# Second-layer attention: the causal cut moves from a masked score to a GpSimd select behind the exponential

## The chip, the cores and the metric

The kernel runs on one core of one Trainium2 chip. The metric is the device time in microseconds of one execution, from launch to end; the median over the runs is the kernel's time.

## The reference

The computation is two layers over an input of 8 sequences of 512 tokens with 128 features. The first layer (a gated state scan and a routed mixture of experts) is not touched by the change. The second layer multiplies a single-head attention by a gate; the gate comes from a block with its own causal attention over 16 heads and a mixture of experts. The change lies in the attention over 16 heads:

```python
q = jnp.concatenate([q_nope, _rope(q_rope)], axis=-1)
k = jnp.concatenate([kv, _rope(k_rope)], axis=-1)
v = jnp.concatenate([kv, jnp.zeros_like(k_rope)], axis=-1)
att = jnp.einsum('bhqd,bhkd->bhqk', q, k) / jnp.sqrt(jnp.float32(D))
mask = jnp.tril(jnp.ones((t, t), dtype=bool))
att = jnp.where(mask, att, jnp.float32(-jnp.inf))
att = jax.nn.softmax(att, axis=-1)
y = jnp.einsum('bhqk,bhkd->bhqd', att, v)
```

## The kernel before

All of it is written by hand: each engine has its own block of code, with semaphores between them, and an engine runs its instructions in the order in which its block issues them. The second layer (`layer1`) walks through *slots*. There are 24 slots for each of the 8 sequences, 192 in all, with some slots ahead and behind for filling and emptying. In every block the same `for slot in range(SLOT0, SLOT1)` loop runs, and a table `WHEN` says in which slot of a sequence a piece of other work (projections, experts, norms, gathers) is issued. "Place 21" below means the slot with number 21 modulo 24.

A slot handles one pair of heads against one group of key tiles. Four heads are a *quad*: six slots, that is three key groups (`kg` 0, 1, 2) times two head pairs. The scores are computed transposed, with keys on partitions and queries along the row. Keys are cut into four tiles of 128; group 0 is key tile 0 (512 queries), group 1 is key tiles 1 and 3 (384 and 128 queries), group 2 is key tile 2 (256 queries). In each of these pieces the first 128 queries form the block on the diagonal, and there keys above the diagonal must not count.

One slot on TensorE (`pe`), in this order:

- `scores(slot)` (L1267) waits until the exponential of the slot before is done (`p_ready`), because there is one score buffer (`bank[1]`), and writes two or four matmuls into it. At the first slot of a quad it also waits for a DMA that brings the maxima (`max_in`).
- `maxima(quad, j)` (L1315) computes, eight slots ahead, scores of another quad the other way round into `bank[0]`, from which VectorE takes the row maxima. It waits until VectorE has read the buffer (`max_used`).
- `mask_scores(slot)` adds a large negative number above the diagonal: one bf16 matmul for each head, the table `mask_t16` times the identity (L1273 for one diagonal block, L1275 for the two of group 1). It then signals `st_psum`, which lets ScalarE start.
- `mask_maxima(j)` does the same in `bank[0]` with `mask16`, and signals VectorE.
- `weigh(quad, kg)` (L1296), in every even slot, multiplies the probabilities of the two slots before by the values. Then comes whatever `WHEN` puts in this slot.

ScalarE runs `exponentials(slot)` (L1589) first in each slot: it waits for `st_psum` and for a free buffer among `RING = 3` buffers of probabilities (`av_done`), writes `probs`, and signals `p_ready`. `take_quad` (L1595) copies a quad's result out of PSUM after its last `weigh`, in the first slot of the next quad.

VectorE runs `reduce_maxima` (L1815) first in each slot, and then, for sequences 3 to 7, one piece of the state scan of the first layer: `enter` (L292, every fourth slot), `step` (L299), `weigh` (L309) and `add` (L316), one a slot.

GpSimd does no work for the attention before the change. It issues the loads of scan rows (L213, `load_rows`) in odd slots, each after a wait for VectorE. It gathers expert rows with eight indirect DMAs at place 21 (L1769) and computes roots on tiles of 128x4 at place 4 (L1775 to L1781) and place 8 (L1784, L1785). Since no instruction of GpSimd waits for a slot, it may run ahead of the other engines.

The transposed maxima (`neg_max_t`) and the gates (`gates_rows`) lie in a tile `turned_rows`; the scan's B and C rows lie in a tile `bc32`.

## Time and profile before

| | us |
|---|---|
| median of 3 runs | 1188.8 (1187.99 to 1196.42) |
| the profiled execution, its own time | 1191.11 |
| its span, from the first to the last instruction | 1189.3 |
| TensorE busy | 1043.3 (88%) |
| VectorE busy | 934.4 (79%) |
| ScalarE busy | 652.7 (55%) |
| GpSimd busy | 302.5 (25%) |

Outside the span lie 1191.11 - 1189.3 = 1.8 us. The first slot with scores starts 397.4 us into the span and the last `weigh` ends near 1150, so the loop that the change touches covers some 750 us. Matmuls are pipelined: how long one takes from TensorE's stream is read from the distance between two starts, not from its duration.

### The profile page before, as it was taken

To read this page: it belongs to the slowest core of one execution; us is meant where nothing else is said; L and a number is where in the kernel's file an instruction comes from. 1 tells how busy PE (TensorE), PEld (TensorE's weight loads), DVE (VectorE), ACT (ScalarE), POOL (GpSimd) and SP (SyncE) were. 2 spreads that over 40 slices of the span, in tenths; PEclk is the share of its full clock that TensorE was granted. 3 is DMA by queue.
4 is the path that set the end of the run, shared out by engine and by line. 5 is a ranking of instruction groups with operands and counts; after the bars stand their busy time and mean duration, and the time that the engine had idled before them with its cause. 6 is when DMAs were issued, how large, how long until landed. Compare 5 with 4: busy or idle time off the path is not lost.

```text
span 1189.3 us, 19164 instructions
## 1 busy us (share of the span) xinstructions
PE 1043.3 (88%) x6725; PEld 665.6 (56%) x6725; DVE 934.4 (79%) x1428; ACT 652.7 (55%) x1218; POOL 302.5 (25%) x371
## 2 busy tenths in 40 slices
PE   6669999999977887889899988998989999999887
PEld 6457877878833443454464454555446446446454
DVE  6857888888648878689889989889998998665525
ACT  3647667757322553466635656557654664563632
POOL 2056454555040420320212042042022130100000
PEclk9669999999978778899999999899998999999999
DMA  6758767778236316325424542543633451130020
GB/s 178 223 183 255 220 213 239 230 232 241 80 113 137 112 66 134 98 84 135 119 88 107 143 129 80 106 126 122 127 115 100 125 126 38 37 73 29 15 52 18
DMA packets 96908, 150.16 MB, mean 126 GB/s; under 512 B 26824, under 2 KB 55824, under 8 KB 96752
## 3 DMA queue, kind: packets, MB, share of 16 engines
q1 hardware_dynamic: 73680, 72.26, 23.4%
q0 software_dynamic: 22976, 76.43, 21.3%
q8 instruction: 55, 0.90, 0.3%
q10 hardware_dynamic: 160, 0.26, 0.1%
q14 instruction: 37, 0.30, 0.1%
HBM read 124.27 MB, written 11.54 MB: 114 GB/s over the span
## 4 chain that ended last, share of the span: by engine, by line
PE 32%; DVE 22%; issue 8%; ACT 7%; DMA 2%; POOL 1%; SPq 0%; DVEq 0%; ACTq 0%; POOLq 0%
PE bank L1267 8%; DVE neg_max L1815 4%; ACT probs L1589 3%; DVE sc_state L299 3%; PE bank L1357 3%; PE bank L1296 2%; PE bank L1315 2%; PE bank L1352 2%; DVE sc_y L316 2%; PE bank L1273 2%; DVE sc_ub L292 2%; PE bank L1275 1%; PE bank L1348 1%; PE bank L1540 1%; ACT q_kind L1631 1%
## 5 line engine op out<-in xcount | busy, mean ns | idle before, releaser
L1589 ACT ACTIVATE probs<-bank 128x1024 f32<-128x1024 f32 (+1 forms) x192 | 168.9, 880 | 221.2 <-PE bank L1273 151.8
L1815 DVE TENSOR_REDUCE neg_max<-bank 128x2 f32<-128x1024 f32 (+3 forms) x256 | 202.3, 811 | 96.7 <-PE bank L1273 60.5
L1267 PE MATMUL bank<-q_all,kk 49*128 49x512 f32 (+3 forms) x1024 | 196.4, 482 | 33.3 <-ACT probs L1589 26.0
L213 POOL DMA_DIRECT2D sc_bc_wide<-scan_bc x128 | 73.0, 572 | 405.7 <-DVE sc_ub L292 196.1
L1267 PEld LDWEIGHTS bank<-q_all,kk 49*128 49x128 f32 x1024 | 84.6, 189 | 131.8 <-ACT probs L1589 58.1
L796 PE MATMUL bank<-xcol,wst 128*128 128x256 f32 x624 | 149.6, 383 | 0.6 <-ACT xcol L858 0.6
L299 DVE TENSOR_TENSOR_SCAN sc_state<-sc_a,sc_ub 128x1024 f32<-128x1024 f32 x64 | 145.8, 2279 | 0.0
L917 POOL DMA_INDIRECT xrow<-sorted_in,token_of x78 | 103.3, 1324 | 118.5 <-PE bank L783 63.3
L1315 PE MATMUL bank<-kr,q_all 48*128 48x512 f32 (+3 forms) x512 | 112.0, 473 | 21.9 <-DVE neg_max L1815 20.9
L796 PEld LDWEIGHTS bank<-xcol,wst 128*128 128x128 f32 x624 | 114.1, 193 | 13.5 <-issue 0.9
L942 DVE SCALAR_TENSOR_TENSOR hid<-bank,wst,gel 128x256 f32<-128x256 f32 x156 | 67.3, 473 | 37.3 <-issue 24.0
L1296 PE MATMUL bank<-probs,vaug 128*32 128x512 f32 (+3 forms) x1024 | 93.1, 460 | 0.0
L292 DVE TENSOR_TENSOR sc_ub<-sc_u,sc_bc_wide 128x1024 f32<-128x1024 f32 x64 | 78.0, 1219 | 16.1 <-DMA sc_bc_wide<-scan_bc 14.2
L1769 POOL DMA_INDIRECT expert_out<-sorted_out,slot x64 | 75.9, 1187 | 54.2 <-POOLq L139 35.1
L251 ACT ACTIVATE sc_a<-sc_dt,neg_a 128x511 f32<-128x511 f32 x128 | 84.2, 711 | 6.0 <-PEq L699 4.6
L812 PE MATMUL bank<-w,hid 128*128 x624 | 84.9, 279 | 0.5 <-DVE hid L942 0.5
L812 PEld LDWEIGHTS bank<-w,hid 128*128 128x128 f32 x624 | 77.1, 191 | 11.6 <-issue 7.6
L1315 PEld LDWEIGHTS bank<-kr,q_all 48*128 48x128 f32 x512 | 48.1, 196 | 56.7 <-DVE neg_max L1815 38.8
L871 ACT ACTIVATE gel<-bank,wst 128x256 f32<-128x256 f32 x156 | 64.6, 477 | 22.9 <-PE bank L796 22.3
L309 DVE TENSOR_TENSOR sc_ub<-sc_state,sc_bc_wide 128x1024 f32<-128x1024 f32 x56 | 67.9, 1213 | 0.0
L316 DVE TENSOR_TENSOR sc_y<-sc_y,sc_ub 128x1024 f32<-128x1024 f32 x56 | 67.9, 1213 | 0.0
L1273 PEld LDWEIGHTS bank<-mask_t,ident 128*128 128x128 bf16 x256 | 14.7, 98 | 46.4 <-issue 42.0
(324 smaller groups left out, 1744.3 us busy)
## 6 DMA issues: line engine op xcount, KB each, us to landing
sc_bc_wide<-scan_bc POOLq DMA_DIRECT2D x128, 512.0 KB, 5.0
wst<-in_wexp SPq DMA_DIRECT2D x39, 512.0 KB, 3.8
rec_wide<-head_recips SPq DMA_DIRECT2D x31, 256.0 KB
p_t<-gates_turned SPq DMA_DIRECT2D x14, 512.0 KB, 6.5
q_all<-p_t SPq DMA_DIRECT2D x48, 128.0 KB, 4.5
q_all<-q_kind SPq DMA_DIRECT2D x46, 128.0 KB, 4.2
sorted_out<-xrow SPq DMA_DIRECT2D x7, 640.0 KB, 6.3
rows_all<-in_x SPq DMA_DIRECT2D x8, 256.0 KB, 5.0
```

What stands on the lines that cost most here:

```text
L251: last = self.nc.scalar.activation(self.v["a"][:, n % 2, j, 1:L], self.v["dt"][:, 1:L], ACT.Exp, scale=self.neg_a[:, state:state + 1])
L292: self.nc.vector.tensor_tensor(v["ub"][:], v["u"][:].unsqueeze(1).to_broadcast([P, PER, L]), v["bc_wide"][:, n % 2, 0, :, :], ALU.mult).th ...
L299: self.nc.vector.tensor_tensor_scan(merged(v["state"][:]), merged(v["a"][:, n % 2, :, :]), merged(v["ub"][:]), 0.0, ALU.mult, ALU.add).the ...
L316: self.nc.vector.tensor_tensor(v["y"][:], v["y"][:], v["ub"][:], ALU.add).then_inc(s["sc_add"], 1)
L796: last = mm(bk(inner(m)[half])[:, i * ROWS:(i + 1) * ROWS], wst[:, w % WB, half * FF + f * P:half * FF + (f + 1) * P], xcol[:, w % 3, :], ...
L812: last = mm(bk(5)[:, r * P:(r + 1) * P], hid[:, m % 4, i, r * P:(r + 1) * P], w2[:, bass.ds(e * FF + f * P, P)], start=False, stop=(f == F ...
L917: nc.gpsimd.indirect_dma_start(out=xrow[:, m, :], out_offset=None, in_=xs[0:B * L], in_offset=bass.IndirectOffsetOnAxis(ap=t["token_of"][: ...
L1267: mm(bank[1][:, par, at:at + n], kk[rows, b % 2, kt * P:(kt + 1) * P], q_all[rows, quad // 2 % 3, pair, kt * P:L].bitcast(F32), start=(at ...
L1296: last = mm(bk(4)[row:row + 32, kt * P:L], vaug[:, b % 2, kt, :], probs[:, (6 * quad + 2 * kg + pr) % RING, par, at:at + L - kt * P], star ...
L1315: mm(bank[0][:, par, at:at + n], q_all[rows, quad // 2 % 3, pair, i * P:(i + 1) * P], kr[rows, b % 2, 0:n], start=(at == 0), stop=False)
L1589: af(probs[:, slot % RING, :, 0:width], bank[1][:, :, 0:width], ACT.Exp, scale=0.125).then_inc(s["p_ready"], 1)
L1815: last = v.tensor_reduce(neg_max[:, quad % 2, pr:4:2, i], bank[0][:, :, at:at + (i + 1) * P], AX, ALU.max, negate=True)
```

## The change

In the second layer `mask_scores` goes. `scores` signals `st_psum` itself, at its last matmul, so the exponential is taken of unmasked scores. GpSimd gets a function `cut(slot)`, called first in each slot: it waits for `p_ready` and sets the places above the diagonal to zero, in place, with one `affine_select` for each diagonal block (one in groups 0 and 2, two in group 1) over both heads, 128x2x128 elements. It signals `cut_ready`, for which `weigh` now waits. There are four buffers of probabilities instead of three. `weigh` moves: group 0 to the slot at 3 modulo 6 and group 1 to 5 modulo 6 (each one slot later), group 2 to the end of the slot at 0 modulo 6, behind all other work of that slot. The space for the fourth buffer comes from laying `bc32`, the maxima and the gates into one tile, `bc_rows`, on partitions of their own, and from dropping `mask_t16`.

```diff
-RING = 3
+RING = 4
...
-        turned_rows = sb("turned_rows", [32 + J * E, 2, P])
-        neg_max_t, gates_t = turned_rows[0:4 * J, :, :], kk[32:32 + E, 0, :]
+        turned_rows = t["scan"]["bc_rows"]
+        neg_max_t = turned_rows[2 * NS + J * E:2 * NS + J * E + 4 * J, 0:2 * P].rearrange("r (q p) -> r q p", q=2)
+        gates_t = kk[32:32 + E, 0, :]
...
-                            mm(bank[1][:, par, at:at + n], kk[rows, b % 2, kt * P:(kt + 1) * P],
-                               q_all[rows, quad // 2 % 3, pair, kt * P:L].bitcast(F32), start=(at == 0), stop=False)
+                            last = mm(bank[1][:, par, at:at + n], kk[rows, b % 2, kt * P:(kt + 1) * P],
+                                      q_all[rows, quad // 2 % 3, pair, kt * P:L].bitcast(F32), start=(at == 0), stop=(kt == key_groups[kg][-1][0]))
+                    last.then_inc(s["st_psum"], 1)
...
-                def mask_scores(slot):
-                    kg = slot % 6 // 2
-                    for par in range(2):
-                        last = masked(bank[1][:, par, :], t["mask_t16"], [at for _, at in key_groups[kg]])
-                    last.then_inc(s["st_psum"], 1)
-
                 def weigh(quad, kg):
                     b = quad // 4
-                    pe.wait_ge(s["p_ready"], 6 * quad + 2 * kg + 2)
+                    pe.wait_ge(s["cut_ready"], 6 * quad + 2 * kg + 2)
...
-                    if 0 <= slot < SLOTS * B:
-                        mask_scores(slot)
                     if 0 <= quad < QUADS:
                         mask_maxima(j)
-                    if slot % 2 == 0 and 2 <= slot <= SLOTS * B:
-                        quad, kg = divmod(slot // 2 - 1, KG)
-                        weigh(quad, kg)
+                    if 3 <= slot < SLOTS * B and slot % 6 in (3, 5):
+                        weigh(slot // 6, slot % 6 // 2 - 1)
+                    if slot == SLOTS * B:
+                        weigh(QUADS - 1, KG - 1)
...
+                    if 6 <= slot < SLOTS * B and slot % 6 == 0:
+                        weigh(slot // 6 - 1, KG - 1)
...
+                def cut(slot):
+
+                    pool.wait_ge(s["p_ready"], slot + 1)
+                    for _, at in key_groups[slot % 6 // 2]:
+                        rows = probs[:, slot % RING, :, at:at + P]
+                        last = g_.affine_select(rows, rows, [[0, 2], [1, P]], ALU.is_ge, 0.0, base=0, channel_multiplier=-1)
+                    last.then_inc(s["cut_ready"], 1)
+
                 for slot in range(SLOT0, SLOT1):
+                    if 0 <= slot < SLOTS * B:
+                        cut(slot)
```

TensorE from the scores of place 23 through place 0 to the scores of place 1 of the next sequence, before. L1267 are scores, L1315 maxima, L1357 is an expert's down projection, L1296 is `weigh`; the one shown is that of group 2, at place 0, and that of group 1 stands in place 22, ahead of these rows.

```order
L1267 MATMUL bank1<-q_all,kk 128x256 x2
L1315 MATMUL bank0<-kr,q_all 128x384 x2
L1315 MATMUL bank0<-kr,q_all 128x128 x2
L1273 MATMUL bank1<-mask_t16,ident16 128x128 x2
L1275 MATMUL bank0<-mask16,ident16 128x256 x2
L1357 MATMUL bank2<-c_wd1,hm 128x128 x10
L1267 MATMUL bank1<-q_all,kk 128x512 x2
L1315 MATMUL bank0<-kr,q_all 128x256 x2
L1273 MATMUL bank1<-mask_t16,ident16 128x128 x2
L1273 MATMUL bank0<-mask16,ident16 128x128 x2
L1296 MATMUL bank2<-probs,vaug 32x256 x4
L1267 MATMUL bank1<-q_all,kk 128x512 x2
```

The same stretch of TensorE (from the scores of place 23 to those of place 1), after; line numbers have shifted (L1266 scores, L1309 maxima, L1290 `weigh`, L1351 down projection).

```order
L1266 MATMUL bank1<-q_all,kk 128x256 x2
L1309 MATMUL bank0<-kr,q_all 128x384 x2
L1309 MATMUL bank0<-kr,q_all 128x128 x2
L1275 MATMUL bank0<-mask16,ident16 128x256 x2
L1290 MATMUL bank2<-probs,vaug 32x384 x4
L1290 MATMUL bank2<-probs,vaug 32x128 x4
L1351 MATMUL bank2<-c_wd1,hm 128x128 x10
L1266 MATMUL bank1<-q_all,kk 128x512 x2
L1309 MATMUL bank0<-kr,q_all 128x256 x2
L1273 MATMUL bank0<-mask16,ident16 128x128 x2
L1290 MATMUL bank2<-probs,vaug 32x256 x4
L1266 MATMUL bank1<-q_all,kk 128x512 x2
```

The matmuls of `mask_t16` are gone from both slots, and the `weigh` of group 1 has come from place 22 to place 23, behind that slot's maxima. The `weigh` of group 2 keeps its slot; in place 0 no other work stands between the masks and it, in other slots it does.

GpSimd's queue of one sequence from the loads ahead of the gather at place 21 to the roots at place 4 of the next, before. L213 are the loads of scan rows, L1769 the gather.

```order
L213 DMA sc_bc_wide<-scan_bc 128x1024 x7
L1769 DMA expert_out<-sorted_out,slot2 128x128 x8
L213 DMA sc_bc_wide<-scan_bc 128x1024 x3
L1775 TENSOR_SCALAR spread2<-mv 128x4
L1776 TENSOR_TENSOR rstd<-spread2,minus_half 128x4
```

The same stretch after, from place 20 on (L212 loads, L1776 gather, L1749 the new selects).

```order
L1749 AFFINE_SELECT probs<-probs 128x2x128 x4
L212 DMA sc_bc_wide<-scan_bc 128x1024
L1776 DMA expert_out<-sorted_out,slot2 128x128 x8
L1749 AFFINE_SELECT probs<-probs 128x2x128 x2
L212 DMA sc_bc_wide<-scan_bc 128x1024
L1749 AFFINE_SELECT probs<-probs 128x2x128 x2
L212 DMA sc_bc_wide<-scan_bc 128x1024
L1749 AFFINE_SELECT probs<-probs 128x2x128 x4
L212 DMA sc_bc_wide<-scan_bc 128x1024
L1749 AFFINE_SELECT probs<-probs 128x2x128
L1782 TENSOR_SCALAR spread2<-mv 128x4
L1783 TENSOR_TENSOR rstd<-spread2,minus_half 128x4
```

Ahead of the gather now stand the four selects of places 20 and 21 with their waits for the exponentials, and the selects of places 22 and 23 stand behind the gather; the select of place 5 stands behind the roots of place 4.

## Rows read from the trace of the kernel before

**Rows 1.** Three stretches: their ends and length, each engine's busy us, granted clock, DMA.

```profile
397.00:501.00 104.00, 86.85 (x514) 43.78 (x513) 78.46 (x104) 49.05 (x83) 25.68 (x32) 0.82 0.36 96
501.00:991.00 490.00, 446.69 (x3082) 252.51 (x3083) 444.13 (x631) 292.33 (x528) 110.86 (x138) 0.98 0.43 114
991.00:1150.00 159.00, 147.29 (x1092) 82.92 (x1090) 94.20 (x159) 83.58 (x145) 6.01 (x11) 1.00 0.18 42
```

**Rows 2.** VectorE's groups from 501 to 991 us: busy us, mean ns, idle before them.

```profile
L1815 DVE TENSOR_REDUCE neg_max<-bank 128x2 f32<-128x768 f32 (+3 forms) x162 | 127.3, 807 | 37.3 <-PE bank L1275 18.9 <-PE bank L1273 18.2
L299 DVE TENSOR_TENSOR_SCAN sc_state<-sc_a,sc_ub 128x1024 f32<-128x1024 f32 x31 | 70.6, 2278 | 0.0
L292 DVE TENSOR_TENSOR sc_ub<-sc_u,sc_bc_wide 128x1024 f32<-128x1024 f32 x30 | 36.5, 1215 | 0.0
```

**Rows 3.** Weight loads of scores waiting for exponentials, same three stretches: us, times, longest.

```profile
PEld bank L1267 <- ACT probs L1589: 8.2, 10, 1.2
...
PEld bank L1267 <- ACT probs L1589: 31.7, 41, 1.5
...
PEld bank L1267 <- ACT probs L1589: 18.2, 19, 1.4
```

**Rows 4.** Timeline of TensorE, slots 117 (885.76) to 121 (899.66): start, us, instruction.

```profile
885.76 1.14 PE L1267 MATMUL bank<-q_all,kk 49*128 49x384 f32 x8
...
886.95 0.39 PE L1275 MATMUL bank<-mask_t,ident 128*128 128x256 bf16 x2
...
898.26 0.28 PE L1273 MATMUL bank<-mask_t,ident 128*128 128x128 bf16 x2
898.38 0.28 PE L1273 MATMUL bank<-mask,ident 128*128 128x128 bf16 x2
898.59 0.64 PE L1296 MATMUL bank<-probs,vaug 128*32 128x256 f32 x8
899.66 1.13 PE L1267 MATMUL bank<-q_all,kk 49*128 49x512 f32 x4 [0.43 <-ACT probs L1589]
```

**Rows 5.** Timeline of ScalarE: exponential of slot 117; another, behind the wait for `kk`.

```profile
887.38 1.02 ACT L1589 ACTIVATE probs<-bank 128x1024 f32<-128x1024 f32 x1 [0.82 <-PE bank L1275]
...
735.11 0.63 ACT L1698 ACTIVATE kr<-kk 128x512 fp32r<-128x512 f32 x1 [3.03 <-DVE kk L1950]
```

**Rows 6.** Timeline of GpSimd in the gather of slot 117.

```profile
886.45 2.29 POOL L1769 DMA_INDIRECT expert_out<-sorted_out,slot  x1 [0.30 <-issue]
889.05 0.94 POOL L1769 DMA_INDIRECT expert_out<-sorted_out,slot  x1 [0.31 <-issue]
...
896.71 0.60 POOL L213 DMA_DIRECT2D sc_bc_wide<-scan_bc  x1
```

**Rows 7.** Timeline of VectorE beside that gather.

```profile
885.62 2.28 DVE L1993 TENSOR_TENSOR hm<-hm,p_t 128x2048 f32<-128x2048 f32 x1
```

**Rows 8.** GpSimd's groups over the whole span, by shape.

```profile
L1769 POOL DMA_INDIRECT expert_out<-sorted_out,slot x64 | 75.9, 1187 | 54.2 <-POOLq L139 35.1 <-issue 19.2
...
L1750 POOL COPY kk<-c_ident 8x512 f32<-8x512 f32 x1 | 0.6, 601 | 42.9 <-ACT probs L1589 42.9
...
L568 POOL MEMSET wk_kind<- 128x256 f32 x1 | 0.3, 311 | 0.0
```

**Rows 9.** Timeline of TensorE: scores of slots 21, 25, 45 and 49.

```profile
493.30 0.99 PE L1267 MATMUL bank<-q_all,kk 49*128 49x384 f32 x4
...
503.75 1.13 PE L1267 MATMUL bank<-q_all,kk 49*128 49x512 f32 x4 [0.43 <-ACT probs L1589]
...
584.07 1.14 PE L1267 MATMUL bank<-q_all,kk 49*128 49x384 f32 x8
...
602.98 1.13 PE L1267 MATMUL bank<-q_all,kk 49*128 49x512 f32 x4 [0.43 <-ACT probs L1589]
```

**Rows 10.** Last root of slot 76 on GpSimd, and the scores of slot 79 on TensorE.

```profile
722.93 1.04 POOL L1781 TENSOR_TENSOR rrms<-spread,minus_half 128x4 f32<-128x4 f32 x1
...
724.52 0.70 PE L1267 MATMUL bank<-q_all,kk 49*128 49x512 f32 x2 [0.19 <-ACT probs L1589]
```

More of the change, by code:

```diff
@@ L202, in store_bc @@
         sp.wait_ge(self.s["sc_bc"], b + 1)
-        sp.dma_start(self.bc_d[b], self.v["bc32"][:, :]).then_inc(self.s["sc_bc_out"], 16)
+        sp.dma_start(self.bc_d[b], self.v["bc_rows"][0:2 * NS, :]).then_inc(self.s["sc_bc_out"], 16)
     def load_rows(self, eng, b, k, what):
@@ L219, in take_bc @@
             act.wait_ge(self.s["sc_bc_out"], 16 * b)
[L220 removed]
+        self.nc.scalar.activation(self.v["bc_rows"][0:2 * NS, :], at[0:2 * NS, :], ACT.Identity,
                                   bias=self.c["bbc"][0:2 * NS, :]).then_inc(self.s["sc_bc"], 1)
@@ L1161, in maximum_rows @@
                     sp.dma_start(rows.rearrange("o h (i w) -> o (h i) w", i=J),
-                                 neg_max_t[0:4 * J, quad % 2, :]).then_inc(max_in[quad % 2], 16)
+                                 neg_max_t[:, quad % 2, :]).then_inc(max_in[quad % 2], 16)
                 def denominators(quad):
```

11 lines of the change are left out of this document (4 added, 7 removed).

## The prediction

> **What bounds the kernel now.** I read the busy times by stage first, then what VectorE and TensorE wait for, then the timelines around the places where GpSimd has long work. The loop with scores falls into three stages [rows 1]. From 501 to 991 us, while the scan runs, VectorE is busy for 444.1 of 490 us: 46 us are idle, and 37.3 of them lie in front of the maxima, behind TensorE's mask matmuls [rows 2]. TensorE is busy for 446.7 us there. The two take turns, and only those 37 us can be won by a faster TensorE. From 397 to 501 us (filling) and from 991 to 1150 us (no scan) VectorE has air, 78 of 104 and 94 of 159 us, and TensorE sets the pace with 87 and 147 us.
>
> The exponential is in that pace through one score buffer: the scores of a slot wait for the exponential of the slot before. The weight loads of scores waited for it 10, 41 and 19 times in the three stages [rows 3].
>
> **What the change removes.** Two mask matmuls a slot. From start to start they take 0.12 us (898.26 to 898.38) where there is one block; where there are two they last 0.39 instead of 0.28 us, so 0.23 us [rows 4]; over the three groups 0.16 us a slot on average.
>
> The exponential starts earlier. In slot 117 the scores end at 885.76 + 1.14 = 886.90, the mask at 886.95 + 0.39 = 887.34, and the exponential starts at 887.38, 0.04 us later [rows 4, 5]. Without the mask it can start at 886.94, so 0.44 us earlier. The full length of the maxima is not won, since the scores are still streaming while the maxima are issued.
>
> Gains by stage. In the last stage (46 slots) 19 waits shrink by 0.44 us and 27 slots by 0.16 us: 8.4 + 4.3 = 12.7 us; I take 10, since some of these exponentials stand behind other ScalarE work. In the filling stage (24 slots) 10 x 0.44 + 14 x 0.16 = 6.6 us; I take 4, as VectorE is the later one in part of it. In the scan stage TensorE comes earlier to the maxima of places 22 and 23 by 0.23 + 0.12 + 0.12 us of masks and by some 0.44 us of an exponential in front: 0.9 us for each of five sequences, about 5 us with the rest (bounds 0 and 37). Together 19 us.
>
> **What it adds, on GpSimd.** 256 selects of 2x128 elements: 32 slots x 4 blocks for groups 0 and 2, twice that for the two blocks of group 1. The trace has none. Below lies a fill of as many elements, 0.31 us [rows 8]; above, the power function on 4 elements, 1.04 us [rows 10], an operation that computes rather than moves; between them a copy of 512 elements, 0.60 us [rows 8]. I take 0.6 us, keep 0.31 and 1.04, and add 0.1 us for a handover. In most slots this hides: `weigh` comes about a slot and a half after the exponential. Where it doesn't hide is the work that GpSimd does in one piece.
>
> *The gather.* At place 21 GpSimd issues eight indirect DMAs. Each takes 0.94 us undisturbed and a gap of 0.30 us [rows 6], 1.19 us in the mean [rows 8]: 9.9 to 11.9 us for eight. The selects of places 22 and 23 stand behind them, and `weigh` of group 2, at the end of place 0, needs both. From the scores of slot 117 on: 1.14 + 0.04 + 1.02 us to the end of the exponential, 1.2 us for two selects, 0.6 + 0.3 us for a load of scan rows [rows 4 to 6], the gather, 1.2 us for two selects, 0.64 us for the `weigh` [rows 4]: 6.1 us and the gather, less 0.5 us because TensorE itself is faster over these slots. That is 15.5 to 17.5 us to the next scores, which before came 13.9 us after (899.66): 1.6 to 3.6 us late. In the first gather within the loop the distance was 10.45 us (493.30 to 503.75), so 5.1 to 7.1 us late; in the second 18.9 us (584.07 to 602.98), so nothing [rows 9]. With the other four like slot 117 the sum is 11.5 to 21.5 us; selects of 0.31 us take the low end to 6, those of 1.04 us the high end to 30. I take 16. TensorE blocks at this `weigh`, so the next scores, maxima and VectorE's reductions are late behind it; at this place VectorE has nothing in store, since before it VectorE itself waits for TensorE at places 22 and 23.
>
> *The roots.* The select of place 5 stands behind the roots of place 4. They ended at 722.93 + 1.04 = 723.97; a select and a `weigh` later it is 723.97 + 0.1 + 0.6 + 0.64 = 725.3, where the scores of slot 79 began at 724.52 [rows 10]: 0.8 us, 0.7 with what TensorE saves. Seven times: 5 us. The roots of place 8 get two selects ahead of them as well, some 3 us, and ScalarE waits for them; I cost that at nothing, because ScalarE waits 3.03 us for VectorE's `kk` in the same slot anyway [rows 5]. Without this cover it would be 3 us for each of seven sequences.
>
> *VectorE beside GpSimd.* The trace shows one direction. The gather's second DMA took 2.29 instead of 0.94 us [rows 6]: VectorE's product of two SBUF tensors ran from 885.62 for 2.28 us [rows 7], and 0.94 us before the DMA's end (888.74) is 887.80, when it finished. So GpSimd waits while VectorE reads two tensors. The other direction, VectorE waiting for a select, no row shows. Its bounds are nothing and 213 selects of the scan stage (160 slots x 4/3) x 0.6 us x 0.22, the share of that stage in which the scan and its first product run (107 of 490 us) [rows 2]: 28 us. I take 10, as half the effect is seen and the other is not.
>
> *The rest.* Behind the last exponential a select stands on the path: 0.7 us. The loads of scan rows are issued behind selects, at most three slots later; they run five and seven slots ahead, so I cost this at nothing; if that lead were used up, VectorE would wait for a load in each chunk. The fourth buffer and the new place of `weigh` add no wait for ScalarE: each `weigh` stands in TensorE's order before the scores whose exponential needs its buffer. The merged tile costs nothing: its parts lie on partitions of their own and no wait is added.
>
> **The sum**, against the profiled execution of 1191.1 us: -19 + 16 + 5 + 10 + 0.7 = +12.7, so 1203.8 us. That execution lies 2.3 us above the median of the runs, so I predict 1201.5 us beside 1188.8, slower by 1.1%.
>
> The Trainium skill has two rules on this. "SBUF — State Buffer", section "SBUF: two separate sides", says that VectorE and GpSimd share a pair of ports as an exclusive lock, held for the whole instruction, between a VectorE operation with two SBUF inputs and a GpSimd operation that reads SBUF; the trace agrees for GpSimd's side (2.29 us), and no row here shows VectorE held up. By it the term of 10 us would be the 28 us of the upper bound, which is the second rival below. "GPSIMD Engine Reference", section "Performance versus the Vector engine", gives about 1.8 cycles an element at 1.2 GHz for a good one-input loop: an estimate of 0.4 us a select, by which the sum would be some 8 us lower.
>
> **The rivals.**
>
> *Faster: GpSimd keeps up.* If selects take 0.31 us, the gather is undisturbed and VectorE is not held, the costs are 6 + 2 + 0.4 us, and with the full gains of 12.7 + 6.6 + 5 us the time falls by 16: 1173 us. For it: GpSimd is busy for only 111 of 490 us in the scan stage [rows 1]. Against it: it works in lumps, and even so the gather outlasts the slots. It decides where the gather's stall is below 1 us each. Chance 0.22.
>
> *Clearly slower: selects hold VectorE.* With 28 us in place of 10, in the stage where VectorE is nearly always busy: 1201.5 + 18 = 1219 us. For it: the lock in one direction [rows 6, 7]. Against it: part of the selects meet the maxima, which read PSUM. It decides from 0.1 us a select on. Chance 0.16.
>
> *No change.* VectorE has a store of work after all at place 0, and the gather's stall costs nothing there: 1201.5 - 16 = 1186 us. For it: VectorE's 444 of 490 us [rows 1]. Against it: TensorE at 899.66 and VectorE's waits behind mask matmuls [rows 2, 4]. Chance 0.13.
>
> *The change does not do what it says.* Exponentials stand behind other ScalarE work and start no earlier: gains of 11 us (70 slots x 0.16) instead of 19, so 1209 us. Against it: in slot 117 ScalarE sat idle for 0.82 us before the exponential [rows 5]. Chance 0.05.
>
> **How the numbers follow.** My forecast has 0.44, with a range of its own from 1193 to 1212 us; half of it lies below 1200.7 us, that is within 1% of 1188.8, which is about what a measurement of this kernel can tell from no change. Faster by over 1%: 0.22. Within 1%: 0.22 + 0.13 = 0.35. Slower: 0.22 + 0.16 + 0.05 = 0.43. The range goes from 1175 us (most of the faster case) to 1223 us (the held VectorE).
>
> **What would show it.** In the new profile: TensorE's weight loads of the group-2 `weigh` waiting for GpSimd's select 2 to 4 us at place 0, in five of six gathers; at place 6 under 1 us. Exponentials starting 0.04 us after the scores' end. Selects near 0.6 us, and longer beside VectorE's products. VectorE's scan operations longer than 1.21 and 2.28 us, or later, if it is held. The last stage shorter by about 10 us. I am wrong if a select is far from 0.6 us, or if TensorE does not wait at place 0.

## The result, and the profile after

The changed kernel takes 1247.4 us (median of 4 runs, 1240.3 to 1249.3) against 1191.7 us on the same chip: a ratio of 1.045, 95% interval 1.039 to 1.052. It is slower, as forecast, but by 54 us where I had said 13. The profiled execution is the fastest of the four, 1240.3 us; its span is 1238.6 us.

Its page: busy time of each engine, TensorE's granted clock in 40 slices, the chain that ended last (by engine, then by line), and the groups of the maxima and of the new selects.

```profile
PE 1051.8 (85%) x6341; PEld 656.7 (53%) x6341; DVE 944.5 (76%) x1428; ACT 652.5 (53%) x1218; POOL 440.5 (36%) x626
...
PEclk9669999999887788789899978979997998999999
...
PE 32%; DVE 16%; POOL 8%; issue 8%; ACT 4%; DMA 3%; SPq 1%; DVEq 0%; ACTq 0%; POOLq 0%
...
L1822 DVE TENSOR_REDUCE neg_max<-bank 128x2 f32<-128x1024 f32 (+3 forms) x256 | 202.5, 812 | 130.6 <-PE bank L1273 107.4
...
L1749 POOL TENSOR_SCALAR_AFFINE_SELECT probs<-probs 128x256 f32<-128x256 f32 x256 | 141.5, 566 | 447.4 <-ACT probs L1584 447.0
```

TensorE has 384 matmuls fewer, yet is busy longer: its mean granted clock over the span is 0.913 instead of 0.946. GpSimd now holds 8% of the chain, 1% before. The three stretches of [rows 1], read again in the new trace:

```profile
397.00:501.00 104.00, 83.53 (x478) 40.32 (x478) 83.59 (x107) 49.65 (x84) 40.63 (x59) 0.84 0.37 100
501.00:991.00 490.00, 418.98 (x2581) 230.42 (x2582) 411.77 (x578) 265.20 (x485) 186.71 (x278) 0.90 0.39 104
991.00:1150.00 159.00, 144.08 (x967) 80.74 (x966) 110.88 (x173) 80.76 (x143) 40.63 (x74) 0.96 0.25 60
```

From 501 to 991 us TensorE was busy for 446.7 us at a clock of 0.98 and VectorE for 444.1 [rows 1]; now it is 419.0 at 0.90, and 411.8. Both have become idler: they wait, for each other and for GpSimd. By the starts of the scores in the two timelines the loss lies there in full: from slot 24 to slot 146 it took 496.5 us (501.17 to 997.7) and now takes 547.4 (498.9 to 1046.3), 51 us more. Some waits of TensorE from 500 to 1150 us (total us, times, longest; PEld are the weight loads):

```profile
PEld bank L1290 <- POOL probs L1749: 29.0, 11, 6.8
...
PEld bank L1309 <- DVE neg_max L1822: 22.7, 17, 2.2
...
PEld bank L1346 <- DVE hm L1864: 11.0, 6, 2.7
```

The first row is new: `weigh` waits for selects. The last stood at 2.4 us before (500 to 1100 us): up projections that wait for VectorE.

### The profile page after: what moved, and what is told of

Same layout as the page of the kernel before. It is cut to its first block, busy times and chain, and to the rows that moved or that the text cites. A ratio compares the mean times of both kernels' runs of the same rounds, so it can differ in the third digit from the quotient of the medians.

```text
span 1238.6 us, 18651 instructions
## 1 busy us (share of the span) xinstructions
PE 1051.8 (85%) x6341; PEld 656.7 (53%) x6341; DVE 944.5 (76%) x1428; ACT 652.5 (53%) x1218; POOL 440.5 (36%) x626
## 4 chain that ended last, share of the span: by engine, by line
PE 32%; DVE 16%; POOL 8%; issue 8%; ACT 4%; DMA 3%; SPq 1%; DVEq 0%; ACTq 0%; POOLq 0%
PE bank L1266 8%; POOL expert_out L1776 6%; PE bank L1290 4%; DVE neg_max L1822 3%; DVE sc_state L298 2%; PE bank L1356 2%; PE bank L1346 2%; ACT probs L1584 2%; PE bank L1309 2%; DMA q_all<-sc_bc_rows 1%; PE bank L1552 1%; POOL probs L1749 1%; PE bank L191 1%; PE bank L1342 1%; DVE sc_ub L308 1%
## 5 line engine op out<-in xcount | busy, mean ns | idle before, releaser
L1749 POOL TENSOR_SCALAR_AFFINE_SELECT probs<-probs 128x256 f32<-128x256 f32 x256 | 141.5, 566 | 447.4 <-ACT probs L1584 447.0
L1266 PE MATMUL bank<-q_all,kk 49*128 49x512 f32 (+3 forms) x1024 | 201.4, 492 | 26.4 <-ACT probs L1584 22.7
L1266 PEld LDWEIGHTS bank<-q_all,kk 49*128 49x128 f32 x1024 | 86.3, 193 | 128.5 <-issue 54.7
L1309 PE MATMUL bank<-kr,q_all 48*128 48x512 f32 (+3 forms) x512 | 116.6, 491 | 30.2 <-DVE neg_max L1822 28.8
L1290 PE MATMUL bank<-probs,vaug 128*32 128x512 f32 (+3 forms) x1024 | 103.8, 507 | 26.3 <-POOL probs L1749 26.2
L212 POOL DMA_DIRECT2D sc_bc_wide<-scan_bc x128 | 73.7, 577 | 73.5 <-DVE sc_ub L291 34.2
L1776 POOL DMA_INDIRECT expert_out<-sorted_out,slot x64 | 78.5, 1226 | 54.1 <-POOLq L138 35.1
L1309 PEld LDWEIGHTS bank<-kr,q_all 48*128 48x128 f32 x512 | 48.7, 200 | 62.7 <-DVE neg_max L1822 38.7
L315 DVE TENSOR_TENSOR sc_y<-sc_y,sc_ub 128x1024 f32<-128x1024 f32 x56 | 68.3, 1220 | 0.0
```

The costliest lines, as they stand in the source:

```text
L1266: last = mm(bank[1][:, par, at:at + n], kk[rows, b % 2, kt * P:(kt + 1) * P], q_all[rows, quad // 2 % 3, pair, kt * P:L].bitcast(F32), sta ...
L1290: last = mm(bk(4)[row:row + 32, kt * P:L], vaug[:, b % 2, kt, :], probs[:, (6 * quad + 2 * kg + pr) % RING, par, at:at + L - kt * P], star ...
L1309: mm(bank[0][:, par, at:at + n], q_all[rows, quad // 2 % 3, pair, i * P:(i + 1) * P], kr[rows, b % 2, 0:n], start=(at == 0), stop=False)
L1749: last = g_.affine_select(rows, rows, [[0, 2], [1, P]], ALU.is_ge, 0.0, base=0, channel_multiplier=-1)
L1776: g_.indirect_dma_start(out=expert_out[:, k, j, :], out_offset=None, in_=ys, in_offset=bass.IndirectOffsetOnAxis(ap=t["slot2"][:, k, b * J ...
```

## The experiments

Ratios are to the kernel before on the same chip, with 95% intervals. "Places" are compared by the distance from one slot's first score matmul to the next, as a mean over the first seven sequences.

### One part at a time

**The weighing moved alone**: the changed kernel with masks back on TensorE and without selects.

```diff
-                    last.then_inc(s["st_psum"], 1)
...
+                    if 0 <= slot < SLOTS * B:
+                        mask_scores(slot)
                     if 0 <= quad < QUADS:
                         mask_maxima(j)
...
-                    pe.wait_ge(s["cut_ready"], 6 * quad + 2 * kg + 2)
+                    pe.wait_ge(s["p_ready"], 6 * quad + 2 * kg + 2)
...
-                    if 0 <= slot < SLOTS * B:
-                        cut(slot)
```

> The weighing in its new places and the fourth buffer alone; masks stay on TensorE, GpSimd does no select. Three theories of the 55 us. Gather: TensorE stalls at place 0 behind GpSimd's gather, and the falls of the clock at places 5, 11 and 20 follow from that; then this run is like before, 1188 to 1195 us. Weighing moved: place 10 has lost its weighing and place 11 has two things to do, so TensorE waits for VectorE's maxima there and the clock falls; places 4/5, 10/11 and 20/21 lost 13 + 21 + 11 us over seven sequences in the changed kernel, so this run takes 1215 to 1240 us, with clock falls at places 5 and 11. Masks: the clock falls because TensorE has less to do without the mask matmuls; then this run is like before, 1188 to 1195.

1224.7 us, 1.0275 (1.0244 to 1.0305). The moved `weigh` alone costs 33 us, which is more than half of the loss. A group-0 or group-1 `weigh` leaves one place and comes to the next, so the places are read in pairs. In some the move is even: 8 and 9 change by -1.12 and +1.06 us, 16 and 17 by -0.50 and +0.59, 22 and 23 by -1.12 and +1.09. In one it gains: 14 and 15, -1.84 and +0.93. In four the old place does not get shorter by what the new one grows: 2 and 3, -0.07 and +0.51; 4 and 5, -0.82 and +1.17; 10 and 11, -0.57 and +2.76; 20 and 21, +0.45 and +1.30.

TensorE from the scores of slot 24 to those of slot 168, in the kernel before, with the storage alone (the run at the end of this part) and with the weighing moved (length, busy us of each engine with TensorE first, granted clock, DMA):

```profile
501.17:1080.01 578.84, 531.98 (x3699) 301.86 (x3699) 505.46 (x736) 340.08 (x617) 115.16 (x146) 0.98 0.40 104
```

```profile
498.84:1081.86 583.02, 536.06 (x3699) 305.05 (x3699) 505.93 (x736) 340.85 (x617) 114.41 (x147) 0.97 0.40 104
```

```profile
505.20:1107.96 602.76, 540.57 (x3702) 305.32 (x3699) 507.80 (x736) 340.55 (x617) 115.71 (x147) 0.97 0.38 100
```

TensorE's idle time, the length less its busy time, is 46.9, 47.0 and 62.2 us: the move adds 15 us of waits. The same matmuls are busy for 8.6 us longer than before and 4.5 us longer than with the storage alone; they run at 1.2 GHz for 37.5 us, in the other two for 20.5 and 30.7. So of the 20 to 24 us that this stretch loses, 15 are waits and 5 to 9 are the clock. The rest of the 33 us lies in the last sequence and outside the loop, and was not followed.

**The gather spread** over places 18 to 21, two DMAs each, in the changed kernel:

```diff
-                    if (b := due(slot, "gather")) is not None:
+                    for j in range(J):
+                        if (b := due(slot + 3 - j, "gather")) is None:
+                            continue
```

> The changed kernel, but the gather's eight indirect DMAs are issued in pairs at places 18 to 21 instead of together at place 21, so that each select waits behind 2.4 us of gather at most. Gather theory: the stall at place 0 is gone, and with it what follows: 1185 to 1200 us, hardly any clock fall in the scan stage. Weighing moved: only the 34 us of places 0 and 1 come back: 1207 to 1220 us, clock falls at 5 and 11 as before. Masks: at most 34 us come back, 1210 to 1225, and clock falls stay anywhere.

1215.6 us, 1.0200 (1.0148 to 1.0251). 0.0254 of the ratio goes, 30 us, and the waits for selects fall from 29.9 to 5.0 us over the span. Places 5, 11 and 21 stay longer (2.50, 2.83, 1.77 us), so the gather did not cause them: the gather theory holds for place 0 alone.

**The masks removed alone**, in the kernel before; the last score matmul signals `st_psum`:

```diff
+                    last.then_inc(s["st_psum"], 1)
...
-                    if 0 <= slot < SLOTS * B:
-                        mask_scores(slot)
```

> The kernel before without the mask matmuls of the scores and with nothing in their place: places above the diagonal stay in the probabilities, so this part of the computation is left out. It gives the pure gain of the removed masks and of the earlier exponential. My prediction's terms: 19 us, so 1167 to 1178 us. Gather and weighing theories: the same. Masks theory (less work lowers the clock): 1190 or more, with a granted clock well below 0.946 and falls in the scan stage.

1179.0 us, 0.9887 (0.9855 to 0.9919). This kernel leaves out the causal cut, so it only prices the masks. The gain is 13 us by the ratio (10 by the medians), not 19, and the masks theory falls: less work on TensorE did not make the kernel slower.

**The selects left out** of the changed kernel (`weigh` waits for the exponentials):

```diff
-                    pe.wait_ge(s["cut_ready"], 6 * quad + 2 * kg + 2)
+                    pe.wait_ge(s["p_ready"], 6 * quad + 2 * kg + 2)
...
-                    if 0 <= slot < SLOTS * B:
-                        cut(slot)
```

> The changed kernel with GpSimd's selects left out (the weighing waits for the exponential alone, and places above the diagonal stay in the probabilities, so this part of the computation is left out). If the terms were as I predicted beside the gather (roots 5, VectorE held by selects 10, last select 0.7) and the gather costs what the spread gather gave back, 32 us, this run takes 1247 - 48 = 1199 us. If selects cost nothing but the stall behind the gather, it takes what the moved weighing costs less what the masks gave: 1224.7 - 10.4 = 1214 us, the same as with the spread gather (1215.6).

1208.2 us, 1.0140 (1.0096 to 1.0185). It lies between the two expectations. This kernel leaves out the causal cut too. To the spread gather (1.0200) it is 0.006, 7 us: the price of 256 selects that do not stand behind the gather. The two intervals overlap, so these 7 us are not clear of nothing.

**The storage alone**: the kernel before with the merged tile and the fourth buffer.

```diff
-RING = 3
+RING = 4
...
-        turned_rows = sb("turned_rows", [32 + J * E, 2, P])
+        turned_rows = t["scan"]["bc_rows"]
```

> The kernel before with only the storage changed: the merged tile of turned rows and the fourth buffer of probabilities; masks and weighing as before, no select. My prediction costed this at nothing: 1188 to 1194 us. If the rows of maxima come late from the merged tile, or the buffers' place matters: 1198 us or more.

1192.7 us, 1.0010 (0.9978 to 1.0042): nothing.

The parts are +2.75% (moved `weigh`) - 1.13% (masks) + 0.6% (selects) + 2.54% (gather) = 4.8%, against 4.5% measured. The last two are by their making the distance from the run without selects to the changed kernel. What the sum tests is that the first two, 1.62% together, give the 1.40% of the run without selects.

### Why the place of the weighing costs so much

**The old places, with selects**: `weigh` in even slots right behind the maxima, the rest as in the changed kernel.

```diff
-                    if 3 <= slot < SLOTS * B and slot % 6 in (3, 5):
-                        weigh(slot // 6, slot % 6 // 2 - 1)
+                    if slot % 2 == 0 and 2 <= slot <= SLOTS * B:
+                        quad, kg = divmod(slot // 2 - 1, KG)
+                        weigh(quad, kg)
...
-                    if 6 <= slot < SLOTS * B and slot % 6 == 0:
-                        weigh(slot // 6 - 1, KG - 1)
```

> The changed kernel, but the weighing stands at its old places again (even slots, right behind the maxima); selects and the fourth buffer stay. Gather theory: the weighing of group 2 now comes even earlier behind the gather, so the stall at place 0 stays or grows: 1240 to 1265 us. Weighing moved: the losses at places 5, 11 and 21 vanish and only the gather's 34 us less the gains stay: 1200 to 1215 us. Masks: clock falls stay, 1235 to 1255.

1251.1 us, 1.0508 (1.0480 to 1.0536). The theory of the moved weighing had 1200 to 1215 us here and missed. What the old places give back, the shorter time to the select takes, at place 0 (behind the gather) and at place 6 (behind the roots, 2.96 us longer than before).

**The ends of even slots**, gather spread; and the same with masks on TensorE and without selects:

```diff
-                    if 3 <= slot < SLOTS * B and slot % 6 in (3, 5):
-                        weigh(slot // 6, slot % 6 // 2 - 1)
...
-                    if 6 <= slot < SLOTS * B and slot % 6 == 0:
-                        weigh(slot // 6 - 1, KG - 1)
+                    if 2 <= slot < SLOTS * B and slot % 2 == 0:
+                        weigh(*divmod(slot // 2 - 1, KG))
```

> The changed kernel with the gather spread over places 18 to 21, and all three weighings at the end of even slots (behind the slot's other work) instead of groups 0 and 1 in odd slots. Theory of the lost cover (in the old even places the weighing filled time in which TensorE waits for VectorE; in the odd ones it stands where TensorE sets the pace): the losses at places 5, 11, 15, 21 and 23 vanish, 1178 to 1190 us, about the gain of the removed masks. If what costs is only that the weighing and what follows it are later: 1210 to 1220 us. If the shorter time to the select counts (about a slot less than in the changed kernel), TensorE waits for GpSimd at even slots: 1195 to 1210 us.

> The run with the weighing moved alone, but to the ends of even slots instead of odd slots (masks on TensorE, no select). In the old place, right behind the maxima, the weighing lies ahead of work of the same slot that waits for VectorE (the up projections of place 16) and of the next slot's maxima. Theory of the lost cover, by the same slot's work: the end of the even slot loses it at place 16, 20 and 22 and keeps it at 10 and 4: 1200 to 1215 us. If only the odd slots are bad: 1189 to 1195 us, and the loss of the run at even ends with selects (1221 us) is the selects'.

1220.6 us, 1.0246 (1.0181 to 1.0310), and without selects 1215.5 us, 1.0201 (1.0157 to 1.0245). My first form of the theory, "odd slots are bad" (1178 to 1190 us for the first run), missed: the even slot is not enough, `weigh` must stand *ahead* of the slot's other work. That second form had 1200 to 1215 us for the run without selects, which came out at its upper end. In that run place 11 is as before (-0.26 us), but places 6, 16, 20 and 22 are longer by 0.90, 0.92, 1.01 and 0.77. From the scores of slot 24 to those of slot 168:

```profile
500.12:1098.23 598.11, 530.71 (x3698) 303.30 (x3698) 507.12 (x736) 339.79 (x617) 111.59 (x145) 0.98 0.39 101
```

That is 19.3 us more than before, and all of it is idle time of TensorE (67.4 instead of 46.9 us). The clock is as before, so the place of `weigh` costs time without it. The reason at place 16, as waits of TensorE (first the run with the storage alone, 500 to 1100 us, where `weigh` has its old places, then the run at even ends without selects, 500 to 1110):

```profile
PEld bank L1353 <- DVE hm L1868: 2.4, 4, 1.0
```

```profile
PEld bank L1353 <- DVE hm L1869: 9.6, 6, 2.3
```

The up projections wait for VectorE. `weigh`, issued ahead of them, used to lie in that wait: it was their cover.

A rival is that only lateness costs: `weigh` and all that needs its result come later (1210 to 1220 us for the first run). TensorE's output projection needs that result, and its waits for it (`PEld` for VectorE's `o`, over the same stretches) are 4.2 us with the storage alone, 6.2 at even ends and 3.5 with the weighing moved alone. That speaks against lateness as the main cost; no run tests it by itself.

At places 10 and 11 it is the lost cover again, with the next slot's maxima. TensorE's timeline before, from the scores of place 10 (837.33) to those of place 12 (844.62):

```profile
837.33 0.70 PE L1267 MATMUL bank<-q_all,kk 49*128 49x256 f32 x4
...
838.52 1.07 PE L1296 MATMUL bank<-probs,vaug 128*32 128x384 f32 x16
...
841.11 0.50 PE L1315 MATMUL bank<-kr,q_all 48*128 48x384 f32 x4 [0.68 <-DVE neg_max L1815]
...
841.89 1.06 PE L1491 MATMUL bank<-c_router,work_b 128*128 128x128 f32 x8
...
844.62 0.70 PE L1267 MATMUL bank<-q_all,kk 49*128 49x512 f32 x2
```

and in the run with the weighing moved alone (853.79 to 863.88), with TensorE's clock from 858 to 862 us in the last row (0.60, behind the length and the busy us of each engine):

```profile
853.79 0.70 PE L1268 MATMUL bank<-q_all,kk 49*128 49x256 f32 x4
...
857.57 0.50 PE L1316 MATMUL bank<-kr,q_all 48*128 48x384 f32 x4 [1.24 <-DVE neg_max L1829]
...
858.43 1.67 PE L1297 MATMUL bank<-probs,vaug 128*32 128x384 f32 x16
860.03 2.08 PE L1493 MATMUL bank<-c_router,work_b 128*128 128x128 f32 x8
...
863.88 1.13 PE L1268 MATMUL bank<-q_all,kk 49*128 49x512 f32 x4
```

```profile
858.00:862.00 4.00, 4.00 (x33) 2.78 (x30) 4.00 (x6) 0.60 (x1) 0.56 (x1) 0.60 0.61 124
```

Before, `weigh` runs while VectorE works off place 10, and TensorE then waits 0.68 us. Moved, TensorE has nothing left in place 10 and waits 1.24 us; `weigh` comes behind the wait, where TensorE sets the pace; and within `weigh` the clock falls to 1.2 GHz, so `weigh` and the router take 1.67 and 2.08 us instead of 1.07 and 1.06. From scores to scores it is 10.09 instead of 7.29 us. Of these 2.80 us the two slow groups are 1.62 and the longer wait for the maxima is 0.56.

**Is it the clock?** Two runs keep TensorE at work in its waits: with the weighing moved alone, five matmuls where `weigh` had stood at places 4, 10, 16 and 22; in the changed kernel, sixteen at place 0 while the gather runs.

```diff
+                    to = claim(7, s["nmt_ready"], quad + 1)
+                    if 0 <= 6 * quad - 2 < SLOTS * B:
+                        keep_clock(to, 5)
                     pe.wait_ge(s["max_used"], 6 * (quad + 1))
-                    to = claim(7, s["nmt_ready"], quad + 1)
```

```diff
                     if 6 <= slot < SLOTS * B and slot % 6 == 0:
+                        if slot % SLOTS == 0:
+                            pe.wait_ge(*held[5])
+                            keep_clock(bk(5), 16)
                         weigh(slot // 6 - 1, KG - 1)
```

> The run with the weighing moved alone (masks on TensorE, no select; 1224.7 us), with five more matmuls of 512 columns, about 1.1 us, ahead of the turned maxima at places 4, 10, 16 and 22, into a bank that is then overwritten: as long as the weighing that stood there before. Clock theory: at places 10 and 11 TensorE's idle time of 1.2 us is what lets its clock fall, and the slow matmuls behind it are most of the loss; with the time filled the clock stays and the run takes 1205 to 1215 us. Lost cover alone: the weighing's own 1.1 us stands where TensorE is the pace, and the filler gives nothing back: 1222 to 1235 us.

1221.1 us, 1.0254 (1.0219 to 1.0289), against 1.0275: within the intervals the same. The falls of the clock at places 5 and 11 are gone (mean clock 0.946 instead of 0.936) and place 11 is longer than before by 0.93 instead of 2.76 us, but places 10 and 22 lose 0.65 and 1.05 us of it to the filler.

> The changed kernel with sixteen matmuls of 512 columns, about 3.5 us, ahead of the group-2 weighing of place 0, into a bank that is then overwritten: TensorE works while GpSimd issues the gather. If the clock, which falls to 1.2 GHz in five of the six stalls, is a good part of the gather's price, those falls vanish and the run takes 1225 to 1240 us. If the wait itself is the price, the filler hides in it and nothing comes back: 1243 to 1252 us.

1251.3 us, 1.0483 (1.0451 to 1.0514): nothing came back. The clock of the same stretch, TensorE behind the stall of place 0, in the changed kernel and in this run:

```profile
717.00:724.00 7.00, 6.68 (x30) 4.28 (x31) 2.80 (x3) 4.52 (x9) 2.17 (x5) 0.51 0.37 125
```

```profile
725.00:732.00 7.00, 6.26 (x51) 4.06 (x50) 4.36 (x6) 5.47 (x10) 2.19 (x6) 1.00 0.45 159
```

The clock (third number from the end) stays up there, and place 1 is 1.6 us shorter a sequence, but other places grow by as much, with falls of their own: 18 from 500 us to the end of the seventh sequence, where the changed kernel has 19. So the falls lengthen the place behind a wait, and keeping the clock up by filler does not pay. What they cost by themselves these two runs can't tell; with the weighing moved alone it is the 5 to 9 us above.

### What selects cost away from the gather

**Each select done twice**, gather spread:

```diff
+                        link(g_.affine_select(rows, rows, [[0, 2], [1, P]], ALU.is_ge, 0.0, base=0, channel_multiplier=-1))
                         last = g_.affine_select(rows, rows, [[0, 2], [1, P]], ALU.is_ge, 0.0, base=0, channel_multiplier=-1)
```

> The changed kernel with the gather spread (1215.6 us), each select done twice, 512 in place of 256. If selects outside the gather cost only what the run without them shows (1208 against 1216, 7 us): 1220 to 1226 us. If they hold VectorE as my prediction's term says, 10 us or more for 256: 1226 to 1245 us. If they are hidden: 1216 us.

1245.4 us, 1.0452 (1.0411 to 1.0494). That is the end of the range that the theory of a held VectorE had. 30 us for the second 256, where the first cost about 7. So the first are cheap because they hide, not because they are small. `weigh` waits for them, over the span, 5.0 us in the run with the spread gather and three times as long here:

```profile
PEld bank L1290 <- POOL probs L1749: 5.0, 10, 1.0
```

```profile
PEld bank L1290 <- POOL probs L1750: 15.5, 15, 2.6
```

These 10 us are a third of the 30. From the scores of slot 24 to those of slot 168 this run is 23.0 us longer than the run with the spread gather (627.25 and 604.29 us). TensorE's idle time is 12.0 us more of it (80.6 and 68.6) and 11.0 us are longer matmuls (546.7 and 535.7 busy, at a clock of 0.92 and 0.94). VectorE's 7.9 us of longer busy time (521.9 and 514.1) lie beside that.

**Old places, gather spread; then the roots cut in two; then loads ahead of selects.** Each run adds one step. The first joins two edits shown above. The second moves the four instructions of `rrms` behind the select of place 5:

```diff
                     if 0 <= slot < SLOTS * B:
                         cut(slot)
+                    if (b := due(slot - 1, "roots")) is not None:
+                        pool.wait_ge(s["rstd_ready"], b + 1)
+                        link(g_.tensor_tensor(spread2[:], rstd[:], rstd[:], ALU.mult))
...
```

The third moves this whole block, `cut` included, from ahead of `scan.load_rows` to behind it.

> The changed kernel with the weighing at its old places and the gather spread over places 18 to 21: the run with the old places (1251 us) without the gather's stall. Places 0 and 1 lost 3.35 + 1.78 us a sequence there, 36 us in seven: 1215 us if that is the gather's alone. What then remains above the run without masks (1179 us) stands at place 6, behind the roots, 2.96 us a sequence, and at place 11. If the selects hurt the early weighing everywhere, 1225 us or more.

1222.6 us, 1.0242 (1.0194 to 1.0289). That lies between its two forecasts. It is again 2.7% for the gather, with `weigh` in another place.

> The run before this one in the list (weighing at its old places, gather spread), with GpSimd's roots cut in two: the second root, of rrms, stands behind the select of place 5, not ahead of it. If place 6 waits for that select behind the roots (1.96 to 3.29 us in seven sequences), about 20 us come back: 1190 to 1198 us, about the kernel before. If something else sets place 6, nothing: 1212 to 1218 us.

1210.1 us, 1.0170 (1.0110 to 1.0229): place 6 falls from 3.31 to 0.30 us above before. The run came out 12 us above the expected range; place 11 stays 1.86 us long, 13 us in seven sequences.

> The run with the weighing at its old places, the gather spread and the roots cut in two (1210 us), with GpSimd's loads of scan rows ahead of the slot's select instead of behind it. There the scores of place 12 and of others waited 14 us in all for the maxima's rows to land (5 us before), and a 512 KB load was issued 1.9 us ahead of them, where before it came after. If the loads moved behind selects collide with the maxima's rows: 1198 to 1204 us. If the rows are late for another reason: 1207 to 1214. If selects now wait behind loads that wait for VectorE, over 1214.

1201.9 us, 1.0084 (1.0045 to 1.0123), in the range of the collision. Place 11 falls to 0.18 us above before. Scores waiting for the maxima's rows, 400 to 1150 us, with the loads behind the selects and then ahead (before: 8.6 us in 6 waits):

```profile
PEld bank L1266 <- DMA q_all<-sc_bc_rows: 20.8, 13, 6.0
```

```profile
PEld bank L1266 <- DMA q_all<-sc_bc_rows: 12.1, 9, 3.8
```

**Masks ahead of the maxima**, in the kernel before, to start the exponential early without a select:

```diff
+                    if 0 <= slot < SLOTS * B:
+                        mask_scores(slot)
                     if 0 <= quad < QUADS:
                         maxima(quad, j)
-                    if 0 <= slot < SLOTS * B:
-                        mask_scores(slot)
```

> The kernel before, with the mask matmuls of the scores right behind the scores instead of behind the maxima. The exponential can start about 0.3 us earlier, and the maxima come 0.1 to 0.2 us later. If the gain of the run without masks (10 us) is the earlier exponential: 1180 to 1185 us. If it is the removed matmuls: 1189 to 1196 us.

1211.9 us, 1.0158 (1.0113 to 1.0203), outside both expectations, 19 us slower. The maxima come later than I had said: at place 10 of the fifth sequence they start 0.85 us after the scores (848.53 to 849.38) where it was 0.35 before (837.33 to 837.68), and the mask that now stands ahead of them starts only at 0.63. The earlier exponential doesn't pay for these 0.50 us; why the mask starts so late is not shown.

**Selects in even slots alone**, masks in odd slots, on the last of the runs above (`weigh` at its old places, gather spread, roots cut, loads first):

```diff
-                    if 0 <= slot < SLOTS * B:
+                    if 0 <= slot < SLOTS * B and slot % 2 == 0:
                         cut(slot)
...
+                    if 0 <= slot < SLOTS * B and slot % 2 == 1:
+                        mask_scores(slot)
```

> A version meant to keep the gain without the waits: selects on GpSimd for the even slots alone, whose select has a whole slot of time before the weighing; the odd slots keep their mask on TensorE. Weighing at its old places, gather spread, roots cut, loads ahead of selects (1202 us with selects in all slots). If the selects' price is TensorE's wait for the select of the slot just before (16 us in 16 waits), it vanishes and half of the masks' gain stays: 1183 to 1189 us, faster than both kernels. If selects cost by their number, 1192 to 1197 us.

1188.5 us, 0.9977 (0.9949 to 1.0006). No wait of `weigh` for a select is left in its trace, where the run with selects in all slots had 16.6 us of them, and the time lies in the range of that theory, and its interval (1184 to 1191 us on this chip) just below the 1192 of the other: the price was the wait for the select of the slot just before, more than the number of selects. The hope to be faster than the kernel before was missed: it is at best even, so no run that keeps the causal cut is clearly faster.

## Why the prediction was wrong

**The step that failed** is "The fourth buffer and the new place of `weigh` add no wait for ScalarE". The storage costs nothing, as said, but the move does not. The sentence fails twice.

First, it looked at ScalarE's buffers and not at `take_quad`, which copies the result of the group-2 `weigh`. ScalarE's waits for it (us, times, longest), with the storage alone (500 to 1100 us) and with the weighing moved alone (500 to 1120):

```profile
ACT o L1596 <- PE bank L1297: 0.2, 1, 0.2
```

```profile
ACT o L1599 <- PE bank L1297: 20.8, 18, 1.5
```

So the move did add a wait for ScalarE. These waits lie behind the group-2 `weigh`, at places 7, 13 and 19, and the loss is not seen there: 6 and 7, 12 and 13, 18 and 19 change by -0.01, -0.04 and -0.53 us a pair.

Second, and this is the price, it did not look at TensorE. Where `weigh` stood, TensorE waits for VectorE (the next slot's maxima at place 10, up projections at place 16), and part of the matmuls of `weigh` was hidden in these waits. Moved, they stand where TensorE sets the pace, and the wait stays. It measured 33 us where the sum has 0: of the 20 to 24 us that lie in slots 24 to 168, 15 are waits of TensorE and 5 to 9 matmuls at the lower clock. The page of the kernel before had the sign, TensorE's waits of maxima for VectorE, which the prediction does not use:

```profile
L1315 PE MATMUL bank<-kr,q_all 48*128 48x512 f32 (+3 forms) x512 | 112.0, 473 | 21.9 <-DVE neg_max L1815 20.9
```

It shows the waits, but not what stands ahead of them and covers more.

**The gather** was right in place and mechanism, and too small: 30 us measured, 16 predicted. The weight loads of that `weigh`, for which I had 2 to 4 us in five of six gathers, waited 6.81, 0.93, 4.93, 4.94, 3.69 and 4.93 us, 26 us together. GpSimd and TensorE in the third of them, changed kernel (place 21 began at 699.13):

```profile
701.40 1.75 POOL L1749 TENSOR_SCALAR_AFFINE_SELECT probs<-probs 128x256 f32<-128x256 f32 x2 [4.75 <-ACT probs L1584]
...
703.96 1.07 POOL L1776 DMA_INDIRECT expert_out<-sorted_out,slot  x1 [0.31 <-issue]
705.34 1.82 POOL L1776 DMA_INDIRECT expert_out<-sorted_out,slot  x1 [0.30 <-issue]
...
709.96 2.06 POOL L1776 DMA_INDIRECT expert_out<-sorted_out,slot  x1 [0.30 <-issue]
...
715.54 0.95 POOL L1776 DMA_INDIRECT expert_out<-sorted_out,slot  x1 [0.30 <-issue]
716.49 0.78 POOL L1749 TENSOR_SCALAR_AFFINE_SELECT probs<-probs 128x256 f32<-128x256 f32 x2
```

```profile
717.32 1.08 PE L1290 MATMUL bank<-probs,vaug 128*32 128x256 f32 x8 [4.76 <-POOL probs L1749]
718.33 2.08 PE L1266 MATMUL bank<-q_all,kk 49*128 49x512 f32 x4
```

The gather took 12.5 us (703.96 to 716.49), not 9.9 to 11.9, with single DMAs of 1.82 and 2.06 us; the selects ahead of it took 1.75 us, not 1.2; and `weigh` took 1.01 us from start to start at half clock, not 0.64. From the scores of place 21 to those of place 1 it is 19.2 us, where I had 15.5 to 17.5.

**The gains** of 19 us were too large: 13 alone. The exponential does start 0.04 us after the scores' end (711.10 + 1.13 to 712.27), as said. But the last stage, where I took 10 us, is not shorter in the changed kernel: from the scores of slot 146 to the span's end it is 191.6 us before and 192.3 after.

**VectorE held by selects** had 10 us in the sum, and is about 6. The scan's four instructions are some 2 us of it: the mean of the scan itself rose from 2278 to 2315 ns, 28 times 37 ns, and the three others by 3 to 18 ns. But all of VectorE's 736 instructions from slot 24 to slot 168 are busy for 508.0 us without selects and for 513.6 us in the changed kernel. GpSimd loses more: its 256 selects take 141.5 us, and 0.41 us each would be 105. In the changed kernel, GpSimd's selects and VectorE's scan:

```profile
730.56 2.75 POOL L1749 TENSOR_SCALAR_AFFINE_SELECT probs<-probs 128x256 f32<-128x256 f32 x2 [2.75 <-ACT probs L1584]
...
733.83 0.42 POOL L1749 TENSOR_SCALAR_AFFINE_SELECT probs<-probs 128x256 f32<-128x256 f32 x1
```

```profile
730.60 2.51 DVE L298 TENSOR_TENSOR_SCAN sc_state<-sc_a,sc_ub 128x1024 f32<-128x1024 f32 x1
```

A select started 0.04 us ahead of the scan; the scan took 2.51 instead of 2.28 us, and the two selects 2.75 us together. Undisturbed, two take 0.78 (716.49 above) and one takes 0.42. The Trainium skill's page "SBUF — State Buffer", section "SBUF: two separate sides", calls the shared ports an exclusive lock for whoever starts first, for the whole instruction; the trace agrees that either can wait, with about 2 us for GpSimd here and 0.23 us for VectorE, less than the 0.38 us that the select still had to run. The upper bound of 28 us took it that each select that meets the scan holds it for its whole length. But GpSimd nearly always came second: 48 selects took over 0.5 us, and 46 of them had started while a VectorE instruction was running.

**The rest.** Selects take 0.566 us in the mean (0.6 said), and that is luck: undisturbed ones take 0.40 to 0.44, and those that wait for VectorE, up to 2.46, lift the mean. Neither sign of being wrong came, since TensorE does wait at place 0; no sign was named for the step that failed. `weigh` waited 29.9 us for selects in all and 26 of them behind the gather, so TensorE waited 4 us for the selects behind the roots and all others (the roots alone had 5). The place 6 waits are 1.03 us at most (under 1 said). That the loads cost nothing wasn't tested in the changed kernel itself; with `weigh` at its old places it was wrong by about 10 us (1.0170 to 1.0084).

With the measured sizes, the roots and VectorE within the 7, the sum is -13 + 33 + 30 + 7 = 57 us, and the change took 54. All four rivals were about selects, the gather and the exponential. None was about the moved matmuls, so the range ended at 1223 us.

## What to carry to other kernels

Before a piece of work is moved on an engine that takes turns with another, look at which wait it lies in: the page shows the wait that is left over, not the work that covers the rest of it. What the move costs is its length at the new place less what the old place really gets shorter by, and where the wait at the old place grows by as much as was taken away, that is the full length. At place 11 a fall of TensorE's clock came with the longer wait, and that belongs to the price. An in-order engine that is 25% busy is no free helper if some of its work comes in one long piece: spread that piece before something is queued behind it.

## What was not expected of the hardware

- Behind TensorE's wait of 1.24 us at place 11 (weighing moved alone) and of 4.76 us at place 0 (changed kernel) its granted clock fell to 1.2 GHz (0.60 from 858 to 862 us, 0.51 from 717 to 724 us). From 500 us to the end of the seventh sequence the clock fell 4 times before and 19 times after, at places 0, 5, 11 and 20 above all. Matmuls that filled the waits kept the clock there, and gave no time back in all.
- With `weigh` at its old places the scores waited 20.8 us for 8 KB transfers of maxima's rows while GpSimd issued its 512 KB loads behind the selects, and 12.1 us with the loads ahead of them (8.6 before). That a load in front delays the rows fits both, but their transfers were not followed one by one.
